# Mixer: a sum moved to GpSimd, its gating one turn later, readout tails in 64x64 tiles, PSUM banks reassigned

**Profiler page.** How to read it: one execution, slowest core, us unless ns; L and a number is a source line. 1 busy time by engine, 2 the same in 40 slices (tenths; PEclk the granted TensorE clock), 3 DMA queues, 4 the chain that set the end, 5 groups by cost and what they waited for, 6 DMA issues and landing times. The chain is left out here.

```text
span 498.5 us, 8707 instructions; the slowest of 8 cores (490.4 to 498.5 us)
## 1 busy us (share of the span) xinstructions
PE 448.4 (90%) x3187; PEld 346.2 (69%) x3187; DVE 281.8 (57%) x680; ACT 255.7 (51%) x527; POOL 159.1 (32%) x135
## 2 busy tenths in 40 slices
PE   5806999999999999999898899999889888999993
PEld 4804678667777777777665567769867776788882
DVE  4187473375555555555488788949428435444442
ACT  4462353544344344344486868775154447566661
POOL 3000475000653545599127000030009110344520
PEclk9855997899999999999999999979999889999998
DMA  7902980005599996600300000000196000456400
GB/s 192 239 24 83 235 206 1 1 1 137 150 326 274 324 288 180 175 1 1 129 0 1 0 2 0 2 0 1 31 251 148 1 9 1 112 149 181 116 1 23
DMA packets 27142, 49.81 MB, mean 100 GB/s; under 512 B 4091, under 2 KB 20068, under 8 KB 26236
## 3 DMA queue, kind: packets, MB, share of 16 engines
q1 hardware_dynamic: 27100, 49.26, 36.2%
HBM read 48.92 MB, written 0.29 MB: 99 GB/s over the span
## 5 line engine op out<-in xcount | busy, mean ns | idle before, releaser
L1112 DVE TENSOR_TENSOR ex_lo<-PS,ex_hi 128x372 bf16<-128x372 f32 x108 | 58.9, 545 | 70.7 <-ACT ex_hi L1075 70.2
L761 POOL TENSOR_TENSOR ex_ul<-ex_f 128x1536 bf16<-128x1536 f32 (+1 forms) x18 | 39.2, 2179 | 151.6 <-DMA ex_fd<-ex_down_dram 151.6
L1031 PE MATMUL PS<-ex_fd,ex_hi 128*124 128x192 bf16 x324 | 80.6, 249 | 2.5 <-DVE ex_lo L1112 2.5
L1033 PE MATMUL PS<-ex_fd,ex_lo 128*124 128x192 bf16 x324 | 80.0, 247 | 0.0
L1032 PE MATMUL PS<-ex_dl,ex_hi 128*124 128x192 bf16 x324 | 78.9, 244 | 0.0
L1075 ACT ACTIVATE ex_hi<-PS 128x372 bf16<-128x372 f32 x108 | 51.9, 481 | 38.6 <-DVE PS L1098 37.1
L1010 PE MATMUL PS<-ex_xh,ex_f 128*128 128x372 bf16 x168 | 53.6, 319 | 1.7 <-DVE ex_lo L1112 1.2
L1014 PE MATMUL PS<-ex_xr,ex_rl 128*128 128x372 bf16 x168 | 53.9, 321 | 0.0
L1013 PE MATMUL PS<-ex_xr,ex_f 128*128 128x372 bf16 x168 | 53.9, 321 | 0.0
L1012 PE MATMUL PS<-ex_xh,ex_ul 128*128 128x372 bf16 x168 | 53.8, 320 | 0.0
L1011 PE MATMUL PS<-ex_xl,ex_f 128*128 128x372 bf16 x168 | 53.7, 320 | 0.0
(11 more groups left out here) (300 smaller groups left out, 857.1 us busy)
## 6 DMA issues: line engine op xcount, KB each, us to landing
ex_f<-ex_up_dram SPq DMA_DIRECT2D x28, 384.0 KB, 8.7
ex_fd<-ex_down_dram SPq DMA_DIRECT2D x18, 576.0 KB, 10.1
ex_f<-ex_up_dram SPq DMA_DIRECT2D x10, 768.0 KB, 7.0
ex_f<-ex_up_dram SPq DMA_DIRECT2D x16, 192.0 KB, 5.2
mm_wr<-mm_wr_dram SPq DMA_DIRECT2D x1, 2304.0 KB, 15.4
mm_wi<-mm_wi_dram SPq DMA_DIRECT2D x2, 1024.0 KB, 12.5
at_w<-at_w_dram SPq DMA_DIRECT2D x4, 480.0 KB, 7.1
tok<-txt_dram SPq DMA_DIRECT2D x2, 924.0 KB, 12.8
```

The lines of the kernel that those rows point to most:

```text
L761: po.tensor_tensor(self.ul[:, h, :], self.f0[:, h, :], self.high(self.f0, h, every), ALU.subtract)
L1031: pe.matmul(y, hi[:, c % NB, t], dh, start=(c == 0 and j != 1), stop=False)
L1033: ins = pe.matmul(y, lo[:, c % NB, t], dh, start=False, stop=(c == IC - 1 and j != 0))
L1112: v.tensor_tensor(lo[:, c % NB, :], up_bank(n), hi[:, c % NB, :], ALU.subtract).then_inc(lo_ready, 1)
```

**Starting point.**

| what | value |
|---|---|
| time, median of 3 runs | 503.51 us (502.79 to 577.85) |
| the profiled execution | 500.26 us; span of its slowest core (core 2) 498.5 us, clock 0.938 |
| busy over the span: PE, DVE, ACT, POOL | 90%, 57%, 51%, 32% |
| PE idle before the last convolution (271.64 us) | 2.16 us, released by VectorE |
| first rotation (DVE L1674) | 278.92 us, after 2.60 us idle, released by ACT's magnitude |
| first readout (PE L1386) | 289.45 us; readouts of chunks 1 to 5 at 296.65, 305.55, 312.75, 318.99 and 324.86 |
| scale spread (PE L1394), first DVE use of it | 330.61 us, 332.29 us |
| first output product (PE L1407) | 337.30 us |

**Computes.**

```python
z = silu(causal_dw_conv(x @ W_in, conv_w))            # values, scores, queries
kvw = k * p_w                                          # p_w: weight of each position
re, im = kvw * cos(phi), kvw * sin(phi)
s_re, s_im = cumsum(re) / cumsum(p_w), cumsum(im) / cumsum(p_w)
match_re = (s_re * q_re + s_im * q_im) * scale
match_im = (s_im * q_re - s_re * q_im) * scale
h = concat(match_re, match_im) * silu(x @ W_gate)
out_n = h * rsqrt(mean(h * h) + 1e-6) * w              # over all 12 heads
y_raw = einsum('blkf,kfn->blkn', out_n, W_readout)     # 384 per head: 192 values, 192 gates
y = y_val * sigmoid(y_gate)
return y @ W_out
```

**Modification.** The sums of `match` go from VectorE to GpSimd for chunks 0 to 4, and `gated(c - 1)` now comes on VectorE after the rotation and the running sums of chunk `c`; chunk 5 stays as it was. GpSimd also adds up the squares, so TensorE takes the mean once, at the end, instead of once in each turn, and the scale is spread between the first and second readout of the last chunk. The third readout step (64 value and 64 gate columns of each head) becomes eight 64x64 matmuls instead of four 64x128 ones, which puts values and gates each in one bank, and ScalarE copies them out with one instruction instead of four. Convolution 12 and gates 4 to 11 get other PSUM banks and a new order. After the loop the busy work of TensorE is 8 matmuls instead of 24. Small things, left out below: where the scaling of the weights and of the gates' values is split, the order of the readout columns, and two table loads.

```diff
-        CB = (0, 1, 6, 7, 0, 1, 6, 7, 0, 1, 6, 7, 6)
+        CB = (0, 1, 6, 7, 0, 1, 6, 7, 0, 1, 6, 7, 4)
...
-        GB = (4, 5, 4, 5, 4, 0, 1, 5, 4, 6, 7, 6)
+        CBGATE = 3
+        GB = (4, 5, 4, 5, 0, 1, 6, 7, 4, 5, 6, 7)
...
+        GBTAKEN = (0, 0, 0, 0, 9, 10, 11, 12, 13, 0, 0, 0)
...
                     after(pe, "z_taken", CBPREV[PLACE[m]] + 1)
+                    if PLACE[m] == NZ - 1:
+                        pe.wait_ge(s["g_ready"], CBGATE)
...
                     after(pe, "g_ready", GBPREV[g] + 1)
-                    if GB[g] in CB:
-                        pe.wait_ge(s["z_taken"], max(i for i in range(NZ) if CB[i] == GB[g]) + 1)
+                    after(pe, "z_taken", GBTAKEN[g])
...
-                def squares(c):
-
-                    if c == 0:
-                        pe.wait_ge(s["g_ready"], 2 * NKC)
-                    pe.wait_ge(s["sq_ready"], 2 * c + 2)
+                def early_squares():
+
+                    pe.wait_ge(s["g_ready"], 2 * NKC)
+                    pe.wait_ge(s["ss_ready"], 2 * LAST - 1)
                     for j in range(NTILE):
-                        for i in range(2):
-                            ins = pe.matmul(squares_out(c, j), sq[:, c % 2, i, j * TP:(j + 1) * TP], mean[:, :],
-                                            start=(i == 0), stop=(i == 1))
+                        pe.matmul(squares_out(j), ss[:, j * TP:(j + 1) * TP], mean[:, :], start=(j == 0), stop=False)
+
+                def last_squares():
+
+                    for i in range(2):
+                        pe.wait_ge(s["sq_ready" if i == 0 else "sq_v"], 2 * LAST + 1 if i == 0 else 1)
+                        for j in range(NTILE):
+                            ins = pe.matmul(squares_out(j), sq[:, LAST % 2, i, j * TP:(j + 1) * TP], mean[:, :],
+                                            start=False, stop=(i == 1 and j == NTILE - 1))
                     ins.then_inc(s["ssq_mm"], 1)
...
+                    if q == 2:
+
+                        for half in range(2):
+                            at = slice(half * EX + 128, half * EX + EX)
+                            for part in range(2):
+                                for i in range(2):
+                                    rows = slice(64 * i, 64 * i + 64)
+                                    ins = pe.matmul(k.PS[rows, RO[n % 2] + half, 0:GT], wr[rows, c, part, at],
+                                                    f[rows, c % 3, part, :], start=(part == 0), stop=(part == 1))
+                                    if half == 1 and part == 1:
+                                        ins.then_inc(s["ro_mm"], 1)
+                        return
                     for part in range(2):
                         for i in range(2):
                             rows = slice(64 * i, 64 * i + 64)
-                            ins = pe.matmul(k.PS[:, RO[n % 2] + i, 0:GT], wr[rows, c, part, q * 128:(q + 1) * 128],
+                            ins = pe.matmul(k.PS[:, RO[n % 2] + i, 0:GT], wr[rows, c, part, q * EX:q * EX + 128],
                                             f[rows, c % 3, part, :], start=(part == 0), stop=(part == 1))
                             if part == 1:
                                 ins.then_inc(s["ro_mm"], 1)
...
-                gate(4)
                 conv(9)
                 conv(10)
                 conv(11)
+                conv(12)
                 spread(0, 0)
                 spread(0, 1)
-                conv(12)
+                gate(4)
...
                 for c in range(NKC):
                     if c + 2 < NKC:
                         spread(c + 2, 0)
+                    if c == LAST:
+                        early_squares()
+                        last_squares()
                     readout(c, 0)
                     if c == LAST:
-                        squares(c)
+                        spread_scale()
                     readout(c, 1)
-                    if c == LAST:
-                        spread_scale()
                     readout(c, 2)
                     if c + 2 < NKC:
                         spread(c + 2, 1)
-                    if c < LAST:
-                        squares(c)
-                k.keep_busy(pe, 24)
+                k.keep_busy(pe, 8)
...
 
                 def square(c):
                     act.wait_ge(s["h_ready"], c + 1)
-                    after(act, "ssq_mm", c - 1)
-                    for i in range(2):
+                    after(act, "ss_ready", 2 * (c - 2) + 1)
+                    for i in range(2 if c < LAST else 1):
                         act.activation(sq[:, c % 2, i, :], f[:, c % 3, i, :], ACT.Square).then_inc(s["sq_ready"], 1)
 
                 def keep(c, q):
                     if q < 2:
                         act.activation((zz, yg)[q][:, c, :, :], read_out(n), ACT.Copy).then_inc(s["kept"], 1)
                         return
-                    keep_half(c, 0)
+                    act.activation(dr[:, c, :, :], read_out(n), ACT.Copy).then_inc(s["kept"], 1)
                     if c + 2 < NKC:
                         magnitude(c + 2)
-                    keep_half(c, 1).then_inc(s["kept"], 1)
-
-                def keep_half(c, i):
...
-                    n = 3 * c + 2
-                    vals, gates = ((slice(0, 64), slice(64, 128)), (slice(64, 128), slice(0, 64)))[i]
-                    to = slice(64 * i, 64 * i + 64)
-                    act.activation(yr[to, c, :], k.PS[vals, RO[n % 2] + i, 0:GT], ACT.Copy)
-                    return act.activation(gr[to, c, :], k.PS[gates, RO[n % 2] + i, 0:GT], ACT.Copy)
...
+                    if c > 0:
+                        gated(c - 1)
                     products(c)
                     if c + 1 < NKC:
                         weighted(c + 1)
-                    match(c)
-                    gated(c)
+                    if c == LAST:
+                        match(c)
+                        gated(c)
                     if EARLY + c < NKC:
...
+                square()
...
                 for c in range(NKC):
                     divisor(c)
+                def match(c):
+                    po.wait_ge(s["prod_ready"], c + 1)
+                    after(po, "ro_mm", 6 * (c - 2))
+                    after(po, "sq_ready", 2 * (c - 2))
+                    po.tensor_tensor(f[:, c % 3, 0, :], ma[:, 1, :], mb[:, 0, :], ALU.add).then_inc(s["f_ready"], 1)
+                    po.tensor_tensor(f[:, c % 3, 1, :], mb[:, 1, :], ma[:, 0, :], ALU.subtract).then_inc(s["f_ready"], 1)
+
+                def sum_squares(c):
+
+                    if c == 0:
+                        po.wait_ge(s["sq_ready"], 2)
+                        po.tensor_tensor(ss[:, :], sq[:, 0, 0, :], sq[:, 0, 1, :], ALU.add).then_inc(s["ss_ready"], 1)
+                        return
+                    for i in range(2):
+                        po.wait_ge(s["sq_ready"], 2 * c + i + 1)
+                        po.wait_ge(s["ss_ready"], 2 * c - 1 + i)
+                        po.tensor_tensor(ss[:, :], ss[:, :], sq[:, c % 2, i, :], ALU.add).then_inc(s["ss_ready"], 1)
+
                 for c in range(EARLY):
                     refine(c)
+                for c in range(LAST):
+                    match(c)
+                    if c > 0:
+                        sum_squares(c - 1)
+                sum_squares(LAST - 1)
 
...
```

More of the change, by code:

```diff
@@ L1149, in __init__ @@
         self.wr = sb("wr", [128, NKC, 2, 2 * EX])
-        self.half = sb("half", [128, 2])
         self.wo = sb("wo", [128, 3 * NKC, D])
@@ L1187, in scale @@
                 weight = self.nw[:, 2 * c + part:2 * c + part + 1]
-                po.tensor_scalar(w[:, 0:128], w[:, 0:128], weight, 0.5, ALU.mult, ALU.mult)
-                po.tensor_scalar(w[:, 128:256], w[:, 128:256], weight, None, ALU.mult)
-                for i in range(2):
-                    at = slice(256 + 64 * i, 320 + 64 * i)
-                    po.tensor_scalar(w[:, at], w[:, at], weight, self.half[:, i:i + 1], ALU.mult, ALU.mult)
+                po.tensor_scalar(w[:, 0:EX], w[:, 0:EX], weight, 0.5, ALU.mult, ALU.mult)
+                po.tensor_scalar(w[:, EX:2 * EX], w[:, EX:2 * EX], weight, None, ALU.mult)
 TH, WINT, PSC, TMP, PSA, STH, CBIAS, NSTH = range(8)
@@ L1222, in vector @@
         v.memset(mw.mean[:, :], 1.0 / (KH * 2 * HH))
-        for i in range(2):
-            v.memset(mw.half[64 * i:64 * i + 64, i:i + 1], 0.5)
-            v.memset(mw.half[64 * i:64 * i + 64, 1 - i:2 - i], 1.0)
         v.wait_ge(s["par_a"], 5)
@@ L1258, in memory_mixer @@
         zq = sb("zq", NQC, 2, GT)
-        r = sb("r", NKC, GT)
-        dd = sb("dd", NKC, GT)
+        dr = sb("dr", NKC, 2, GT)
+        dd, r = dr[:, :, 0, :], dr[:, :, 1, :]
         f = sb("f", 3, 2, GT)
@@ L1266, in memory_mixer @@
         sq = sb("sq", 2, 2, GT)
+        ss = sb("ss", GT)
         z0, st, sa, pw, pd, iv = (sb(n, L) for n in ("z0", "st", "sa", "pw", "pd", "iv"))
         wk = sb("wk", 2, L)
```

(49 more changed lines are left out.)

**Predicted.** The prediction took TensorE as the bound before the change (7.20 us a turn), then a new circle. Loop +12, start -3.5 and end about -4 left +4.5 us, clock another +3: 510.5 us, range 502 to 520.

**Outcome.** New time over old: 1.0396, so slower.

| kernel | median us (range) | ratio to before, 95% interval |
|---|---|---|
| before | 503.15 (500.91 to 577.85) | |
| changed | 522.79 (521.23 to 524.40) | 1.0396 (1.0361 to 1.0431) |

The changed kernel is slower by 19.6 us, outside the range of 502 to 520 us. The profiled execution took 522.84 us, the span of its slowest core (core 6) 521.1 us, against 498.5 us before (core 2).

What follows compares the result with a forecast made beforehand.

Steps and rivals of the forecast that it cites:

- The circle itself: Mixer's loop: next readout starts about 5.0 us after the last ends; turn 10.2 instead of 7.2 us, four turns +12 us.
- The clock: Readouts in the mixer's loop: TensorE idles some 3 us a turn, so part may run at half clock, another +3 us.
- The end of the loop: End of the mixer's loop: a shorter chain for the scale and less busy work, about -4 us.
- The start: Ahead of the loop: banks let the last convolution go 2 us earlier; first readout near 286 instead of 289.45 us, -3.5.
- The doubled third readout step: Each readout on TensorE: four to eight matmuls, two at a time, adding about 1.3 us to 4.02 us.
- the strongest way to the other side: 64x64 tiles overlap four at a time, readouts 4 us or less, clock holds, head and tail gains win: 500 us.

**Why the prediction was wrong.**

The main cause of the slowdown is one moved instruction. VectorE's multiplication by the gates (the gating), which releases the readout of a chunk, was put behind the rotation and running sums of the next chunk, and that rotation waits, through ScalarE's magnitude, for the last readout step of the chunk before. Readout, copy, magnitude, rotation, sums, gating and the next readout became one circle. With this lag alone put into the kernel before, it took 526.8 us against 503.2 (ratio 1.044; about 6.5 us of that ahead of the loop, by a copy that the old banks waited for); with the lag alone taken out of the changed kernel, it took 507.5 us against 522.8; with the lag kept but the magnitude and the second half of TensorE's spreading of weights (the second spread) taken out of the readout's way, 506.9 us.

Two steps of the forecast failed. The fallen clock was put at +3 us and cost 9.3, and the end of the loop was put at -4 us and came out at about +2. The mechanism, the circle, was forecast as it is.

- **The circle itself: right, in mechanism and size.** The forecast was 5.0 us from the end of a readout to the next, some 3 us of them idle on TensorE, and a turn of 10.2 us; measured were 5.05 us, 3.02 us and, at full clock, 10.4 us. Four turns were put at +12 us. At full clock they took 41.7 us (the changed kernel with busy work in the gap) against 27.84 us before, +13.8: the readout is 5.4 and not 5.2 us, and the fourth turn before was only 6.2 us, since the last chunks need no further spread ahead, and nothing of this gain is left when the circle sets the turn.
- **The clock: right in mechanism, wrong in size.** The forecast gave +3 us for readouts at half clock. Filling the gap with 24 matmuls of busy work, the circle unchanged, brought 9.3 us (522.8 to 513.5). On the slowest core that is 7.2 us in the loop (48.9 to 41.7 us from first to fifth readout) and 2.4 us behind it. The forecast took half clock for a part of the readouts; in fact on the slowest core every readout behind a gap began at a clock of 0.50: its first two steps took 5.33, 5.33, 4.26 and 5.14 us instead of 2.77. Since the readout lies on the circle, each lost microsecond is a microsecond of the turn.
- **The end of the loop: wrong in sign.** A gain of 4 us was forecast from the shorter chain for the scale and 16 fewer matmuls of busy work. From fifth readout to first output product the changed kernel took 18.5 to 19.4 us against 15.1 us before (18.3 on the two cores whose clock fell there); at full clock it still is 17.0. Two readouts with a doubled third step lie in this stretch, 2.7 us of added work. And ScalarE's square of the last chunk, which the scale needs, stands behind the copy of the third step: on the slowest core the gated chunk was ready at 343.17 us, the square began at 346.60, and TensorE idled 0.58 us for it. The forecast counted what left the stretch and not what entered it.
- **The start: right in sign, too large.** The forecast gave the new PSUM banks 3.5 us. They took away the 2.16 us in which TensorE idled ahead of the last convolution, but it now idles 2.43 us a little later, for the first weighted values, and the clock fell there as well (0.61 in the 1.4 us behind it). From first rotation to first readout it is 10.9 us instead of 10.5, since the gating stands behind the next chunk's rotation and sums, and two instructions of VectorE of 0.54 and 0.55 us took 1.03 and 1.20 us beside GpSimd's adds. The gain of the start was 2.2 us, not 3.5.
- **The doubled third readout step: right.** The forecast was 1.3 us more work. The step took 2.65 us in place of about 1.3, which is two matmuls at a time; four at a time, the strongest way to the other side, did not happen. With the step as before, in the changed kernel, the time was 517.9 us, 4.9 us less, so it is a part of the loss on the circle and not the cause of it.

The terms of the forecast add up to 511 us, half a microsecond above the 510.5 us that it states. It thus failed in two terms of its sum: the clock, +3 where it was 9.3, and the end of the loop, -4 where it was about +2 at full clock. These are 12 us, and 3 more came from the circle (+13.8 for +12) and the start (-2.2 for -3.5); against them stands that the slowest core of before had itself lost about 5 us to a fallen clock (29.5 against 27.84 us in the loop, 18.3 against 15.1 us behind it). Laid on 510.5 us, these differences give 521 us, where 522.8 were measured.

What is left open: with the circle open the kernel was still 0.5 to 0.8% slower than before. Its loop took 33 to 34 us (27.84 before), where TensorE's work is 7.4 us a turn. With magnitude and spread moved, a shorter circle of 8.0 us is left, from the copy of the first readout step to the next readout; with the gating moved back, VectorE waits 1.57 us a turn for GpSimd's adds and its own instructions are slowed beside GpSimd, 8.8 us a turn. These and the longer end are seen in the traces, but no run tells their shares apart.

**What to carry to other kernels.**

When an instruction is moved one turn later, follow what the instructions now in front of it wait for; if that leads back to the same stage of the turn before, three engines with slack become one chain, and the turn is the sum of the links. Then price the gap twice: once as waiting, once as the clock that TensorE loses behind it, for every pass and not for some, since the slowest core sets the time. And when work is made shorter in one place by making it longer in another (four copies to one, four matmuls to eight), look for the chains that carry the longer part: here it lay on the circle and twice on the end.

**What the runs showed of the hardware.**

- On core 6 of the changed kernel the granted clock fell to 0.50 (1.2 of 2.4 GHz) while TensorE idled 3.02 us, with 2.0 us of small matmuls ahead of the gap; with the lag alone in the kernel before, it fell in a gap of 1.89 us behind 3.3 us of small matmuls (core 0: 0.81 in the gap, 0.50 in the 3.1 us behind it). But it does not always fall. On core 3 of the changed kernel two readouts behind the same idle time of 3.02 us ran at full speed (2.77 us for the first two steps), and first to fifth readout took 43.3 us there against 48.9 on core 6. The same program with the same gaps thus differs by 5.6 us between cores; with the gap filled, seven cores agree to 0.02 us.
- No gap is needed. In the kernel before, one readout of the loop took 5.71 us instead of 4.02 on three of the eight cores, although TensorE shows no idle time ahead of it, only 3.25 us of the small matmuls of spreads and squares (93 columns and 1 column). From the windows of core 2:

```profile
289.45:293.40 3.95, 3.95 (x25) 2.21 (x24) 3.85 (x6) 2.36 (x5) 0.00 (x0) 1.00 0.00 2
293.40:296.65 3.25, 3.25 (x30) 3.16 (x28) 1.61 (x4) 3.20 (x8) 0.00 (x0) 1.00 0.00 0
296.65:300.00 3.35, 3.35 (x13) 1.99 (x14) 3.31 (x5) 1.85 (x4) 0.00 (x0) 0.52 0.02 5
```

- VectorE's multiply of two SBUF operands (128x744, float32) took 0.91 to 0.93 us alone and 1.61 to 1.70 us beside GpSimd's add of two SBUF operands, and GpSimd's add 1.28 in place of 0.97 us; the running sums, with one operand in PSUM, stayed at 1.75 us for two where they ran 0.8 us beside it (core 0 of the kernel with magnitude and spread moved, at 313.48 us). The Trainium skill, "SBUF — State Buffer", section "SBUF: two separate sides", says that a VectorE operation with two SBUF inputs and a GpSimd operation that reads SBUF take a shared pair of ports as an exclusive lock, the later one waiting. The traces agree in which instructions grow and which do not.
- Eight 64x64 matmuls of 372 columns took as long as eight of 64x128 (2.65 and 2.70 us, from start to start): issued in pairs, rows 0 to 63 to output partitions 0 to 63 and rows 64 to 127 to 64 to 127, the narrower output saved nothing.
